# Attention on one core: weights stationary and values with a column of ones moving, results turned per tile

**Trace summary.** The page is one execution under the profiler, slowest core; times in us unless marked ns, Lnnn a source line. Parts: engine busy times, 40 slices in busy tenths (PEclk is TensorE's granted clock), DMA queues, the critical chain, the costliest instruction groups (busy, mean ns, idle before and its releaser), DMA issues. The chain is left out here.

```text
span 2753.5 us, 62005 instructions
## 1 busy us (share of the span) xinstructions
PE 2446.4 (89%) x21988; PEld 2236.8 (81%) x21988; DVE 2127.2 (77%) x5308; ACT 1375.2 (50%) x2649; POOL 1498.5 (54%) x1401
## 2 busy tenths in 40 slices
PE   3999999999999999999999999858777776389997
PEld 3899989998999899988999899847666665389897
DVE  5777787778777877788778877657888887556878
ACT  2555555555555555555555455346545444155542
POOL 7555565556555655565556655553232266272545
PEclk7999999999999999999999999979998888699999
DMA  5210011101110101011100002021001022496854
GB/s 127 68 43 33 12 53 46 46 20 53 46 46 19 53 35 38 28 25 63 46 31 20 22 15 73 16 79 59 25 25 41 25 70 95 163 314 199 250 175 159
DMA packets 130625, 189.59 MB, mean 69 GB/s; under 512 B 13424, under 2 KB 105072, under 8 KB 130416
## 3 DMA queue, kind: packets, MB, share of 16 engines
q1 hardware_dynamic: 116592, 149.00, 16.2%
q0 software_dynamic: 13824, 37.77, 4.6%
HBM read 86.05 MB, written 74.97 MB: 58 GB/s over the span
## 5 line engine op out<-in xcount | busy, mean ns | idle before, releaser
L318 POOL TENSOR_TENSOR hid_lo<-hid,hid_hi 128x512 fp32r<-128x512 f32 x384 | 511.7, 1345 | 51.5 <-ACT hid_hi L413 50.7
L408 ACT ACTIVATE hid<-ps_hid,b 128x512 f32<-128x512 f32 x384 | 264.6, 689 | 424.7 <-PE ps_hid L36 345.1
L34 PE MATMUL ps_hid<-w_hi,hid_lo 128*128 128x256 f32 x1536 | 449.0, 292 | 3.6 <-POOL hid_lo L318 3.6
L35 PE MATMUL ps_hid<-w_lo,hid_hi 128*128 128x256 f32 x1536 | 436.3, 284 | 0.0
L36 PE MATMUL ps_hid<-w_hi,hid_hi 128*128 128x256 f32 x1536 | 435.7, 284 | 0.0
L340 POOL TENSOR_TENSOR rs<-ve,minus_half 128x1 f32<-128x1 f32 x192 | 130.8, 681 | 510.9 <-DVE ve L611 510.4
L34 PE MATMUL ps_hid<-h1T_hi,w_lo 128*128 128x512 f32 x768 | 307.1, 400 | 10.4 <-ACT hid L408 8.4
L34 PEld LDWEIGHTS ps_hid<-w_hi,hid_lo 128*128 128x128 f32 x1536 | 295.8, 193 | 15.2 <-issue 11.2
L35 PE MATMUL ps_hid<-h1T_lo,w_hi 128*128 128x512 f32 x768 | 302.7, 394 | 0.0
L36 PE MATMUL ps_hid<-h1T_hi,w_hi 128*128 128x512 f32 x768 | 301.5, 393 | 0.0
L35 PEld LDWEIGHTS ps_hid<-w_lo,hid_hi 128*128 128x128 f32 x1536 | 296.1, 193 | 0.0
(11 more groups left out here) (280 smaller groups left out, 7198.6 us busy)
## 6 DMA issues: line engine op xcount, KB each, us to landing
hraw<-state SPq DMA_DIRECT2D x48, 512.0 KB, 3.0
sorted_x<-zeros SPq DMA_DIRECT2D x20, 1024.0 KB, 5.5
f_xb<-sorted_x SPq DMA_DIRECT2D x80, 256.0 KB, 4.0
sorted_z<-f_zb SPq DMA_DIRECT2D x80, 256.0 KB, 3.0
w_raw<-in_w SPq DMA_DIRECT2D x12, 1024.0 KB, 9.9
w_raw<-in_moe SPq DMA_DIRECT2D x48, 128.0 KB, 2.3
y_dram<-a_y SPq DMA_DIRECT2D x8, 512.0 KB, 2.9
w_raw<-y_dram SPq DMA_DIRECT2D x8, 512.0 KB, 5.6
```

Source lines behind the costliest of these rows:

```text
L34: pe.matmul(out, a[1], b[0], start=first, stop=False)
L35: pe.matmul(out, a[0], b[1], start=False, stop=False)
L318: pool.tensor_tensor(hid_lo[:, f, :], hid[f % 2][:, :], hid_hi[:, f, :].bitcast(F32), ALU.subtract).then_inc(hid_lo_ready, 1)
L408: act.activation(hid[f % 2][:, :], ps_hid[f % 2][:, :], ACT.Relu, bias=b1[:, f:f + 1]).then_inc(hid_ready, 1)
```

**Old kernel.**

| What | Value |
|---|---|
| Time, median of 3 runs | 2752.86 us (2751.93 to 2754.24) |
| Profiled execution: its own time, and its span | 2755.41 us, 2753.5 us |
| Busy over the span | PE 2446.4 us (89%), PEld 2236.8 (81%), VectorE 2127.2 (77%), POOL 1498.5 (54%), ACT 1375.2 (50%) |
| First and last reciprocal of the attention stage | 1847.6 and 2333.3 us, 64 of them |
| Mean granted TensorE clock | 0.955 of full speed |

**Task.**

```python
h = encoder(x, embed, ...)                      # 6 layers, B = 8 sequences of T = 512, D = 256
h = h + attention(layernorm(h), ...)
h = h + experts(layernorm(h), ...)              # gate: 4 of 16 experts for each token, 2 shared experts

def attention(x, Wq, bq, Wk, bk, Wv, bv, Wo, bo):
    nh, hd, half_w = 16, 16, 32
    q = (x @ Wq + bq).reshape(B, S, nh, hd)     # k and v likewise
    ...
    scores = jnp.einsum('bqhd,bkhd->bhqk', q, k) / sqrt(hd)
    band = jnp.abs(idx[:, None] - idx[None, :]) <= half_w
    scores = jnp.where(band[None, None, :, :], scores, -jnp.inf)
    attn = jax.nn.softmax(scores, axis=-1)
    out = jnp.einsum('bhqk,bkhd->bqhd', attn, v).reshape(B, S, Hs)
    return out @ Wo + bo
```

**Modification.** The mix now has the turned probabilities as weights (128 keys x 64 queries) and the values of one head moving, with a column of ones beside them (16 + 1 columns). The results come out with queries on the rows, and the sum of a query and head stands beside its 16 values, once. VectorE takes the reciprocal of 8 sums per row and multiplies. When both halves of a tile are done, PE turns the tile (two transposes into the same bank as the mix's results), ACT copies the high part and VectorE subtracts it for the low part; before, the high part was copied by ACT and the low part subtracted by POOL, once for each unit. The projection of a tile comes one slot later, and with it the residual, the second normalization and the gate. The bias of the values is no longer added to them: it goes through the output projection once (bv x Wo + bo), and the sum is added to each tile by one more matmul; POOL's addition of bo goes. The copies of values and the first normalization of sequences 1 to 7 move from VectorE to ACT. ACT's exponentials of a unit are issued in two halves, with the copy of the turned result between them. The diff, cut to its core:

```diff
-PAIR = 2 * HD
+HS = HD + 1
...
-        ps_o, ps_sum = ps_x[:, 0:P], ps_x[:, P:2 * P]
+        ps_o = ps_x[:, 0:HC * HS].rearrange("p (h d) -> p h d", d=HS)
+        ps_oT = ps_x[:, T // 2:T].rearrange("p (k t) -> p k t", k=KD)
...
-            def add_bo(w):
-
-                pool.wait_ge(x_in[w % 3], 16 * (w // 3 + 1))
-                pool.wait_ge(x_ready, 4 * w + 4)
-                pool.tensor_tensor(x[w % 3][:, :, :], x[w % 3][:, :, :], bo[:, :].unsqueeze(1).broadcast_to([P, TT, D]),
-                                   ALU.add).then_inc(hb_ready, 1)
...
-            def oT_low(w, n):
-                pool.wait_ge(oT_hi, 8 * w + n + 1)
-                pool.tensor_tensor(oT[1][:, n % 2, :], oT_f[n % 2][:, :], oT[0][:, n % 2, :].bitcast(F32),
-                                   ALU.subtract).then_inc(oT_lo, 1)
...
+            def x_norm(w, i):
+                act_e.wait_ge(nb_ready, w)
+                wait(act_e, xT_ps, 2 * w)
+                act_e.activation(xn[:, i, :], x[w % 3][:, i, :], ACT.Identity, bias=nb[:, i:i + 1],
+                                 scale=rs[:, i:i + 1]).then_inc(x_ready, 1)
+
+            def values(w, m):
+
+                wait(act_e, o_ps, 8 * (w - 1) + 2 * m + 2)
+                act_e.wait_ge(v_ps, 4 * w + m + 1)
+                act_e.activation(vw[:, 2 * m:2 * m + 2, :, 0:HD], ps_v[m % 2].rearrange("p w (h d) -> p w h d", d=HD),
+                                 ACT.Copy).then_inc(v_ready, 1)
...
-            def oT_high(w, n):
-                act_e.wait_ge(oT_ready, 8 * w + n + 1)
-                wait(act_e, wo_ps, 4 * w + n // 2)
-                act_e.activation(oT[0][:, n % 2, :], oT_f[n % 2][:, :], ACT.Copy).then_inc(oT_hi, 1)
+            def oT_high(w, i):
+                act_e.wait_ge(oT_ps, 4 * w + i + 1)
+                wait(act_e, wo_ps, 4 * w + i)
+                act_e.activation(oT[0][:, :, :], ps_oT, ACT.Copy).then_inc(oT_hi, 1)
...
-                if unit(slot - 4):
-                    oT_high(*unit(slot - 4))
                 if unit(slot - 1):
-                    exp(*unit(slot - 1))
+                    exp(*unit(slot - 1), 0)
                 for w, r in active(slot):
+                    if r in (6, 8, 10, 12):
+                        oT_high(w, (r - 6) // 2)
+                if unit(slot - 1):
+                    exp(*unit(slot - 1), 1)
+                for w, r in active(slot):
+                    if w > 0 and r == -5:
+                        for i in range(TT):
+                            x_norm(w, i)
...
-            def x_norm(w, i):
-
-                dve.wait_ge(rs_ready, 4 * w - 4 + i + 1)
-                wait(dve, xT_ps, 2 * w)
-                dve.tensor_scalar(xn[:, i, :], x[w % 3][:, i, :], mv[:, i, 0:1], rs[:, i:i + 1], ALU.subtract,
-                                  ALU.mult).then_inc(x_ready, 1)
+            def x_shift(w):
+
+                dve.wait_ge(rs_ready, 4 * w)
+                dve.wait_ge(x_ready, 4 * w)
+                dve.scalar_tensor_tensor(out=nb[:, :], in0=mv[:, :, 0], scalar=-1.0, in1=rs[:, :], op0=ALU.mult,
+                                         op1=ALU.mult).then_inc(nb_ready, 1)
+
+            def widen_bv():
+                dve.wait_ge(consts_in, 16 * 8)
+                dve.tensor_copy(bv_wide, bv[:, :].unsqueeze(2).broadcast_to([P, KD, P])).then_inc(wide_ready, 1)
+                dve.tensor_tensor(one_row_each[:, :], ident[:, 0:1].broadcast_to([P, P]),
+                                  ident[:, P // 2:P // 2 + 1].broadcast_to([P, P]), ALU.add).then_inc(bias_step, 1)
+
+            def sum_bias():
+                dve.wait_ge(bias_ps, 1)
+                dve.tensor_tensor(bias_sum, ps_c[:, 0:D], bo, ALU.add).then_inc(bias_step, 1)
+                dve.wait_ge(bias_step, 2)
+                dve.tensor_copy(bias[:, :], bias_sum).then_inc(bias_step, 1)
+                dve.wait_ge(bias_step, 3)
+                dve.tensor_tensor(bias[P // 2:P, :], bias_sum[P // 2:P, :], bias[P // 2:P, :].bitcast(F32),
+                                  ALU.subtract).then_inc(bias_step, 1)
+                dve.wait_ge(bias_step, 4)
...
-            def values(w, m):
-
-                wait(dve, oT_ps, 8 * (w - 1) + 2 * m + 2)
-                if w == 0 and m == 0:
-                    dve.wait_ge(zeros_ready, 1)
-                    dve.wait_ge(consts_in, 16 * 8)
-                dve.wait_ge(v_ps, 4 * w + m + 1)
-                for odd in range(2):
-                    dve.tensor_tensor(
-                        vw[:, 2 * m:2 * m + 2, odd::2, HD * odd:HD * odd + HD],
-                        ps_v[m % 2].rearrange("p w (h d) -> p w h d", d=HD)[:, :, odd::2, :],
-                        bv[:, :].rearrange("p (h d) -> p h d", d=HD)[:, odd::2, :].unsqueeze(1).broadcast_to(
-                            [P, 2, HEADS // 2, HD]), ALU.add).then_inc(v_ready, 1)
...
 
             def divide(w, n):
 
-                dve.wait_ge(oT_ps, 8 * w + n + 1)
-                wait(dve, oT_lo, 8 * w + n - 1)
-                dve.reciprocal(inv[:, :], ps_sum).then_inc(inv_ready, 1)
+                i, c = n // 2, n % 2
+                dve.wait_ge(o_ps, 8 * w + n + 1)
+                wait(dve, o_ready, 8 * w + n)
+                dve.reciprocal(inv[:, :], ps_o[:, :, HD]).then_inc(inv_ready, 1)
                 dve.wait_ge(inv_ready, 8 * w + n + 1)
-                dve.tensor_tensor(oT_f[n % 2][:, :], ps_o, inv[:, :], ALU.mult).then_inc(oT_ready, 1)
+                wait(dve, oT_ps, 4 * w + i - 1)
+                dve.tensor_tensor(o[i % 2][:, c, :].rearrange("p (h d) -> p h d", d=HD), ps_o[:, :, 0:HD],
+                                  inv[:, :].unsqueeze(2).broadcast_to([P, HC, HD]), ALU.mult).then_inc(o_ready, 1)
+
+            def oT_low(w, i):
+                dve.wait_ge(oT_hi, 4 * w + i + 1)
+                dve.tensor_tensor(oT[1][:, :, :], ps_oT, oT[0][:, :, :].bitcast(F32), ALU.subtract).then_inc(oT_lo, 1)
 
             def residual(w, i):
 
                 dve.wait_ge(wo_ps, 4 * w + i + 1)
-                dve.wait_ge(hb_ready, w + 1)
                 dve.tensor_tensor(x[w % 3][:, i, :], ps_wo, x[w % 3][:, i, :], ALU.add).then_inc(h2_ready, 1)
...
+                    if r in (6, 8, 10, 12):
+                        oT_low(w, (r - 6) // 2)
+                if slot == -2:
+                    widen_bv()
+                if slot == -1:
+                    sum_bias()
+                for w, r in active(slot):
+                    if w > 0 and r == -5:
+                        x_shift(w)
                     if r == -4:
                         xT_low(w, 0)
                         xT_low(w, 1)
-                    if r in (-2, -1, 1, 3):
-                        values(w, (-2, -1, 1, 3).index(r))
-                    if r in (6, 8, 10, 12):
-                        residual(w, (r - 6) // 2)
-                        y_stats(w, (r - 6) // 2)
                     if r in (7, 9, 11, 13):
-                        y_norm(w, (r - 7) // 2)
+                        residual(w, (r - 7) // 2)
+                        y_stats(w, (r - 7) // 2)
+                    if r in (8, 10, 12, 14):
+                        y_norm(w, (r - 8) // 2)
                     if w > 0 and r + 9 in range(TT):
                         x_stats(w, r + 9)
-                    if w > 0 and r == -5:
-                        for i in range(TT):
-                            x_norm(w, i)
                 for w, r in active(slot):
-                    if r in (10, 14):
-                        yT_low(w, (r - 10) // 4)
+                    if r in (11, 15):
+                        yT_low(w, (r - 11) // 4)
                 for w, r in active(slot):
-                    if r - 16 in range(5):
-                        gate(w, r - 16)
+                    if r - 17 in range(5):
+                        gate(w, r - 17)
...
-            def mix(w, n):
+            def project_bias():
+
+                pe.wait_ge(wide_ready, 1)
+                pe.wait_ge(attn_in, 16 * (4 + HEADS))
+                for c in range(KD):
+                    m = pe.matmul(ps_c[:, 0:D], bv_wide[:, c, :], both.attn_raw[3][:, c, :], start=c == 0,
+                                  stop=c == KD - 1)
+                m.then_inc(bias_ps, 1)
+
+            def mix(w, n, slot):
 
                 i, c = n // 2, n % 2
                 pe.wait_ge(pT_ready, 8 * w + n + 1)
-                wait(pe, oT_ready, 8 * w + n)
+                wait(pe, o_ready, 8 * w + n)
+
+                wait(pe, oT_lo, tiles_turned(slot))
                 if c == 0:
-                    pe.wait_ge(v_ready, 2 * (4 * w + i + 1))
+                    pe.wait_ge(v_ready, 4 * w + i + 1)
                 if w == 0 and n == 0:
-                    pe.wait_ge(ones_ready, 3)
-                for bank, sums in ((ps_o, False), (ps_sum, True)):
+                    pe.wait_ge(ones_ready, 1)
+                for h in range(HC):
                     for b in range(2):
-                        for odd in range(2):
```

(124 more changed lines are left out.)

4 lines of the change are left out of this document (1 added, 3 removed).

**Estimate beforehand.** VectorE, the attention stage's busiest engine, was taken as the main but not only limit; about 70% of its 71 us saving, 50 us, less 1 us for the gate, gave 2752.9 - 49 = 2704 us, range 2674 to 2738.

**After the run.** Slower: a run takes 3.8% more time than it did.

| | before | changed |
|---|---|---|
| Time, median of 4 runs each | 2753.55 us (2751.93 to 2762.27) | 2864.53 us (2858.85 to 2865.45) |
| Ratio to before, 95% interval | | 1.0381 (1.0361 to 1.0401) |
| Profiled execution: span | 2753.5 us | 2863.2 us |
| First to last reciprocal of the stage | 1847.6 to 2333.3 us | 1836.7 to 2441.0 us |

The change makes the kernel 111 us slower; 49 us of gain were forecast. The stage starts 11 us earlier and takes 604.3 us instead of 485.7, 118.6 us more. The rest of the span differs by 2 us.

What follows compares the result with a forecast made beforehand.

Steps and rivals of the forecast that it cites:

- VectorE loses 71 us of work: Attention stage: cheaper reciprocals (50 us), copies (27) and normalization (11) leave VectorE; low part (13) and small operations (4) come.
- ACT gains about 20 us: Attention stage: ACT takes over copies of values and normalization of seven sequences, roughly 20 us more, and has the room.
- PE stays about even: Attention stage: 64 mixing matmuls a unit become 16 with wider weights; two transposes and a bias matmul per tile are added.
- 70% of VectorE's saving shows in the time: Attention stage: VectorE is not the only limit, PE at times waits for ACT, so 50 of 71 us count.
- 1 us for a gate that comes a slot later: The gate comes one slot later, which gives back 1 us of the gain.
- The other side: Every second unit PE holds for division, turning and reads; 2.5 us exposed for 32 tiles loses 80 us: 2783; slower 0.08.

**Why the prediction was wrong.**

The change was forecast to make the kernel 49 us faster, 2704 us; it took 2864.53 us, 111 us more than before. Main cause: turned results and mixed results share one PSUM bank, and the two waits in PE's queue that keep its writers and readers apart cost 119 us of the attention stage. With the turned results kept out of that bank and not used (the projection then takes unturned results, of the same size), and the work of all engines about the same, the stage took 484.8 us instead of 604.3, and the kernel 2745.96 us. With two plain waits put back into that kernel, for the same division and just ahead of the same mix but with no turned result behind them, the stage took 587.1 us and the kernel 2847.12 us: the waits alone bring back 102 of the 119 us. About 71 us of it are PE standing still, and 48 us are PE doing the same instructions at a lower granted clock, 0.76 against 0.84.

The stage in each kernel, from the first to the last reciprocal; idle is the length less PE's busy time:

| Kernel | Stage us | PE busy us | PE idle us | Granted clock |
|---|---|---|---|---|
| Before | 485.7 | 369.3 | 116.4 | 0.90 |
| Before, with two plain waits on every second slot | 516.1 | 375.3 | 140.8 | 0.88 |
| Changed | 604.3 | 454.6 | 149.7 | 0.76 |
| Changed, mix of 68 columns | 583.1 | 434.8 | 148.4 | 0.80 |
| Changed, turned results out of the shared bank | 484.8 | 406.3 | 78.6 | 0.84 |
| Changed, turned results out of the shared bank, two plain waits | 587.1 | 439.9 | 147.2 | 0.77 |
| Changed, turned results out of the shared bank, mix of 68 columns | 458.4 | 372.0 | 86.4 | 0.93 |

The two plain waits hold PE on every second slot until VectorE has divided a unit and until it has found the row maxima of another. In the runs with 68 columns each matmul of the mix moves the values and sums of four heads in place of one head's 17 columns, over the same results, so three heads of four come out wrong; they are tests of the time alone.

Point by point:

- **VectorE loses 71 us of work, by cheaper reciprocals and by copies and normalizations that move to ACT: right.** It is busy 409.6 us before and 335.5 after, 74.1 less. The reciprocal of 8 sums takes 206 ns where 180 was counted from a smaller one.
- **ACT gains about 20 us: right.** 259.8 to 284.5 us.
- **PE stays about even: wrong as time.** The work is about even: with a mix of 68 columns and no shared bank PE was busy 372.0 us at a clock of 0.93, against 369.3 at 0.90 before. (The mix is 32 matmuls a unit in the trace, down from 64; the forecast set the 64 of the trace against the 16 of the changed program.) But the step took for granted that PE keeps its clock. In the changed kernel PE was busy 85 us longer at a clock of 0.76. With 17 columns in the mix the clock was 0.84 even without the waits, and PE busy 37 us longer than before; with 68 columns this was gone.
- **70% of VectorE's saving shows in the time: this step failed.** It priced the new waits of PE at nothing in the likeliest case, though the diff puts two of them into the queue on every second slot. Without the waits the saving did reach PE's idle time, which fell by 38 us, to 78.6, but the lower clock of the narrow mix took it back, and the stage was as long as before (484.8 against 485.7 us); with 68 columns it was 27 us shorter. The waits then brought the idle time to 149.7 us, above where it was before.
- **1 us for a gate that comes a slot later: small, as counted.** The span behind the last reciprocal grew by 2 us.
- **The other side, 2.5 us of exposed hand-over for each of 32 tiles, 80 us lost and 2783 us:** this mechanism came, and its price was near: PE waited 62.2 us for the division and 62.0 us for the low part of the turned tile, and 71 us of that, 2.2 us a tile, is idle time that the kernel without them hasn't. What the sum lacked was the clock, twice: the waits cost another 48 us of busy time, and of the 50 us of gain that it subtracted the kernel without the waits showed 14 (2745.96 against 2759.53 us). A slower kernel was given a chance of 0.08.

How the clock belongs to it: in the three pairs that differ by the waits alone or nearly so, the clock falls with the added idle time, from 0.90 to 0.88 for 24 us of it, from 0.84 to 0.77 for 69 us and from 0.93 to 0.80 for 62 us. The Trainium skill's "TensorE: Matmul & The Clock Gate", Part 1, puts it as "the default state is throttled, and activity releases the throttle"; the three pairs agree with that in direction.

A single slot shows the fall but not its cause: in the changed kernel 32 score matmuls take 1.10 us, and 1.99 us after a stop of 2.19 us, the narrow mix of 17 columns and the gate's 12 matmuls of 16 columns. With the turned results kept out of the shared bank the same pair is again 1.10 and 1.99 us, with no such stop ahead of the mix; with the mix widened to 68 columns in that kernel it is 1.10 and 1.10 us.

What stays open: the same two plain waits cost the kernel before 30 us of its stage and the changed arrangement 102 us. Part of it is that PE in the kernel before already stood still for 116 us, so that new waits fell into old ones; the idle times end up alike, at 140.8 and 147.2 us. The other part is busy time, 375 against 440 us at clocks of 0.88 and 0.77. Widening the mix to 68 columns in the changed kernel gave 20 us of that back and no more (454.6 to 434.8 us). The waits are as dear with the wide mix, 125 us of the stage, as with the narrow one, 119. So the narrow mix isn't why they are dear, and what holds the clock up in the old arrangement, with its 64 mixing matmuls of 64 columns for each unit, was not tried.

**What to carry to other kernels.**

When a change puts a second tile into a PSUM bank in use, write down every wait that keeps the bank's writers and readers apart, follow each to the engine step that ends it, and price it as PE idle time in the likeliest case, not as a risk at the edge. Split a stage into PE's busy and idle time and the granted clock, before and after: when an engine has fewer instructions and more busy time, look whether its clock has fallen; here the stops cost 71 us by their own length and another 48 us by the lower clock. A matmul form that moves few columns at a time can cost no more by its own rows (1.11 us a unit against 1.17) and still come with a lower clock for all that stands beside it (0.84 against 0.93), so compare the times of unchanged matmuls.

**What the runs showed of the hardware.**

- The mix of 32 matmuls with weights of 64 columns takes 1.11 us for 17 moving columns and 1.17 us for 68, both at the higher level (granted clock 1.00 in either stretch); with 68 the stage's granted clock was 0.93 in place of 0.84 when PE had no new waits, and 0.80 in place of 0.76 when it had them. Without the waits, four times the columns for 0.06 us a unit gave back 34 us of PE's busy time.
- PE's lower level stretched unchanged rows by nearly two: the score matmuls of one unit took 1.10 us at a granted clock of 1.00 and 1.99 us at 0.50.
- At the head of the stage POOL's filling of the value tile falls from 3.51 us for 128x4096 to 0.33 us for 128x128. The changed stage begins 11 us earlier; what of that comes from the filling was not taken apart.
